# Keys of the first layer projected for two pairs at once, and the block between the loops in a finer order

## What was changed

In the first layer, the weights of two neighbouring key heads are loaded side by side and projected together, for two pairs; the units are reordered (`place`) so that the two pairs of a batch entry follow each other. The even unit of two projects the keys of both (`keyed`). The rounding and the remainder are written in two parts, lower partitions into the key tile of the first unit and upper ones into that of the second, and two transfers per half (`swap`) copy them within SBUF to the other 64 partitions. The scores wait for these transfers at steps 0 and 4. Odd units project queries alone, both halves through slot 0. The probability tiles are cut to the length they need, and the squares of the norm use other memory. In the block between the loops, the feed-forward goes by pieces of one (token group, hidden tile) instead of whole groups, the down products of one group stand between the next group's pieces, and the roots of groups 7 and 8 stand between Silus; norm.apply of group 7 moves from GpSimd to VectorE.

```diff
-        self.Kh0, self.Kl0 = ([sb(f"{n}{k}", [P, 512], F32R) for k in range(2)] for n in ("Kh0", "Kl0"))
+        self.K0 = [sb(f"K0{k}", [P, 2, 512], F32R) for k in range(3 if self.shared else 2)]
+        self.K1 = [sb(f"K1{k}", [P, 2, 512], F32R) for k in range(2 if self.shared else 1)]
         self.Qh1, self.Ql1 = (sb(n, [P, 512], F32R) for n in ("Qh1", "Ql1"))
-        self.Kh1, self.Kl1 = (sb(n, [P, 512], F32R) for n in ("Kh1", "Kl1"))
-        self.prob = [[sb(f"prob{h}{i}", [P, SEQ]) for i in range(4)] for h in range(2)]
+        self.prob = [[sb(f"prob{h}{i}", [P, (5 + i) * P]) for i in range(4)] for h in range(2)]
...
+    def place(self, u):
+
+        if self.shared:
+            return u // 4 * 2 + u % 2, u // 2 % 2
+        return u // 2, u % 2
+
+    def last_unit(self, p):
+        return p // 2 * 4 + 2 + p % 2 if self.shared else 2 * p + 1
+
+    def keyed(self, u):
+
+        return not self.shared or u % 2 == 0
+
+    def slot(self, u, m):
+
+        return m % 2 if self.keyed(u) else 0
+
+    def count_projections(self):
+
+        self.split_index, self.split_before = {}, {}
+        last = {}
+        for u in range(self.units):
+            for m in range(4):
+                if m % 2 == 0 and not self.keyed(u):
+                    continue
+                r = self.split_index[u, m] = len(self.split_index)
+                self.split_before[u, m] = last.get(self.slot(u, m))
+                last[self.slot(u, m)] = r
+
+    def projected(self, s, slot):
 
 
         u, t = (s + 6) // QT, s % QT
         if t not in (0, 2) or not 0 <= u < self.units:
             return ()
-        return ((u, 2), (u, 3)) if t == 0 else ((u, 0), (u, 1))
+        return tuple((u, m) for m in ((2, 3) if t == 0 else (0, 1))
+                     if (u, m) in self.split_index and self.slot(u, m) == slot)
 
     def split_count(self, u, m):
-        return 4 * u + m
+        return self.split_index[u, m]
+
+    def keys_of(self, u, half):
+
+        if half == 0:
+            return self.K0[u % (3 if self.shared else 2)]
+        return self.K1[u % 2 if self.shared else 0]
 
     def split_of(self, u, m):
-        if m == 0:
-            return self.Kh0[u % 2], self.Kl0[u % 2]
-        if m == 1:
-            return self.Qh0[u % 2], self.Ql0[u % 2]
-        return (self.Kh1, self.Kl1) if m == 2 else (self.Qh1, self.Ql1)
+        if m % 2 == 0:
+            k = self.keys_of(u, m // 2)
+            return k[:, 0, :], k[:, 1, :]
+        return (self.Qh0[u % 2][:], self.Ql0[u % 2][:]) if m == 1 else (self.Qh1[:], self.Ql1[:])
+
+    def split_parts(self, u, m):
+
+        if m % 2 == 0 and self.shared:
+            return tuple((rows, *(x[rows] for x in self.split_of(u + j, m)))
+                         for j, rows in enumerate((slice(0, D), slice(D, P))))
+        return ((slice(0, P), *self.split_of(u, m)),)
...
-        if self.nq == 2:
-            for twice in range(2):
-                sp.dma_start(raw[:, 1, twice * D:(twice + 1) * D], self.w_k[:, p * D:(p + 1) * D]).then_inc(loaded, 16)
+        if self.shared:
+            if p % 2 == 0:
+                sp.dma_start(raw[:, 1, :], self.w_k[:, p * D:(p + 2) * D]).then_inc(loaded, 16)
...
+    def swap(self, sp, u, half):
+
+        sp.wait_ge(self.split_lo, self.split_count(u, 2 * half) + 1)
+        low, high = slice(0, D), slice(D, P)
+        first, second = (self.keys_of(u + j, half).bitcast(F32) for j in range(2))
+        sp.dma_start(first[high, :, :], first[low, :, :]).then_inc(self.swapped, 16)
+        sp.dma_start(second[low, :, :], second[high, :, :]).then_inc(self.swapped, 16)
+
+    def swap_count(self, u, half):
+        return 32 * (u // 2 * 2 + half + 1)
+
     def sync(self, sp):
+        if self.shared:
+            for u in range(0, self.units, 2):
+                for half in range(2):
+                    self.swap(sp, u, half)
+                if u % 4 == 0:
+                    for p in (u // 2, u // 2 + 1):
+                        if p >= 2:
+                            sp.wait_ge(self.filled, self.fill["out", 2 * self.last_unit(p - 2) + 1] + 1)
+                            self.load_out(sp, p)
+                    for p in (u // 2 + 2, u // 2 + 3):
+                        if p < self.pairs:
+                            sp.wait_ge(self.w_ready, p - 1)
+                            self.load(sp, p)
+            return
...
-            p, b, k = u // BATCH, u % BATCH, (u // BATCH) % 2
-            part, half = 1 - m % 2, m // 2
+
+
+            p, b = self.place(u)
+            k, part, half, slot = p % 2, 1 - m % 2, m // 2, self.slot(u, m)
             tok = slice(b * SEQ + half * 512, b * SEQ + (half + 1) * 512)
-            if m == 0:
+            if half == 0:
                 wait(pe, self.w_ready, p + 1)
-            if half == 0:
-                wait(pe, self.split_lo, self.split_count(u, m) - 2 + 1)
-            elif u > 0:
-                wait(pe, self.maxed, 2 * (QT * u - 1) + m % 2 + 1)
-            else:
-                wait(pe, self.split_lo, self.split_count(u, m) - 2 + 1)
-            if m != 2:
-                e = (QT * (u - 1) - 2, QT * (u - 1) - 1, None, QT * u - 3)[m]
+            if half == 1 and u > 0:
+                wait(pe, self.maxed, 2 * (QT * u - 1) + slot + 1)
+            elif self.split_before[u, m] is not None:
+                wait(pe, self.split_lo, self.split_before[u, m] + 1)
+            if half == 0 or slot == 1:
+                e = QT * u - 3 if half == 1 else QT * (u - 1) - 2 + slot
                 if e >= 0:
                     self.wait_emptied(pe, self.fill["turn", e, 1, 1])
-            out = core.S[m % 2][:, 512:1024]
+            out = core.S[slot][:, 512:1024]
...
+                if self.shared:
+                    pe.wait_ge(self.swapped, self.swap_count(u, t // 4))
...
-            nc.scalar.activation(self.split_of(u, m)[0][:], core.S[m % 2][:, 512:1024], ACT.Copy)\
-                .then_inc(self.split_hi, 1)
+            for rows, hi, lo in self.split_parts(u, m):
+                part = nc.scalar.activation(hi, core.S[self.slot(u, m)][rows, 512:1024], ACT.Copy)
+            part.then_inc(self.split_hi, 1)
...
-            hi, lo = self.split_of(u, m)
             wait(dve, self.split_hi, self.split_count(u, m) + 1)
-            nc.vector.tensor_tensor(lo[:], core.S[m % 2][:, 512:1024], hi[:].bitcast(F32), ALU.subtract)\
-                .then_inc(self.split_lo, 1)
+            for rows, hi, lo in self.split_parts(u, m):
+                part = nc.vector.tensor_tensor(lo, core.S[self.slot(u, m)][rows, 512:1024], hi.bitcast(F32),
+                                               ALU.subtract)
+            part.then_inc(self.split_lo, 1)
...
+            for u in range(NF):
+                hide(u)
+            for c in range(1, 4):
+                for f in range(NF):
+                    hide(NF * c + f)
+                    down(c - 1, f)
+                    if c == 2 and f == 1:
+                        norm.turn(pe, 7)
+                down(c - 1, 3)
             norm.turn(pe, 8)
-            down(3)
-            pe.wait_ge(hidden, 4 * NF)
+            for k in range(4):
+                down(3, k)
...
+            first, second = range(0, 2), range(2, LANES)
             gate(0)
-            norm.square(act, 7)
+            norm.round(act, 5)
             gate(1)
+            norm.round(act, 6)
             gate(2)
+            norm.square(act, 7, first)
+            gate(3)
+            norm.square(act, 7, second)
+            gate(4)
+            gate(5)
             norm.root(act, 7)
-            norm.square(act, 8)
+            gate(6)
+            norm.square(act, 8, first)
+            gate(7)
+            norm.round(act, 7)
+            norm.square(act, 8, second)
+            gate(8)
             norm.root(act, 8)
-            norm.round(act, 7)
+            gate(9)
+            gate(10)
+            gate(11)
             norm.square(act, 9)
-            gate(3)
             norm.round(act, 8)
             norm.root(act, 9)
             norm.square(act, 10)
...
             norm.stats(dve, 7)
             multiply(0)
+            norm.rest(dve, 5)
             multiply(1)
+            norm.rest(dve, 6)
+            multiply(2)
+            multiply(3)
+            multiply(4)
             norm.variance(dve, 7)
+            multiply(5)
             add(0)
-            multiply(2)
             norm.scale(dve, 7)
+            norm.apply(dve, 7)
+            stats(0)
+            multiply(6)
+            multiply(7)
+            norm.rest(dve, 7)
+            multiply(8)
             norm.variance(dve, 8)
+            add(1)
             norm.scale(dve, 8)
-            add(1)
-            norm.rest(dve, 7)
+            multiply(9)
+            stats(1)
+            multiply(10)
+            multiply(11)
+            add(2)
+            stats(2)
+            norm.rest(dve, 8)
             norm.variance(dve, 9)
-            multiply(3)
-            add(2)
```

(97 more changed lines are left out.)

25 lines of the change are left out of this document (11 added, 14 removed).

## The computation

```python
def _L0_attn_ref(inputs, W_qkv, W_out):
    B, S, _ = inputs.shape                      # 2, 1024
    qkv = inputs @ W_qkv
    q = qkv[..., :Q_DIM].reshape(B, S, NUM_Q_HEADS, HEAD_DIM).transpose(0, 2, 1, 3)
    k = qkv[..., Q_DIM:Q_DIM + KV_DIM].reshape(B, S, NUM_HEADS, HEAD_DIM).transpose(0, 2, 1, 3)
    v = qkv[..., Q_DIM + KV_DIM:].reshape(B, S, NUM_HEADS, HEAD_DIM).transpose(0, 2, 1, 3)
    k = jnp.repeat(k, NUM_QUERIES, axis=1)
    v = jnp.repeat(v, NUM_QUERIES, axis=1)
    ...
    scores = jnp.einsum('bhqd,bhkd->bhqk', q, k) / math.sqrt(HEAD_DIM)
    scores = scores + bias[None]
    scores = jnp.where(causal[None, None], scores, -jnp.inf)
    attn = jax.nn.softmax(scores, axis=-1)
    out = jnp.einsum('bhqk,bhkd->bhqd', attn, v)
    out = out.transpose(0, 2, 1, 3).reshape(B, S, Q_DIM)
    return out @ W_out

def _L0_ffn_ref(x, w_gate, w_up, w_down):
    ...
    gate = jnp.einsum('bsd,hd->bsh', x, wg)
    up = jnp.einsum('bsd,hd->bsh', x, wu)
    h = jax.nn.silu(gate) * up
    return jnp.einsum('bsh,dh->bsd', h, wd)

x = x + _L0_attn_ref(_layernorm(x, axis=-1), L0_attn_W_qkv, L0_attn_W_out)
x = x + _L0_ffn_ref(_layernorm(x, axis=-1), L0_ffn_w_gate, L0_ffn_w_up, L0_ffn_w_down)
x = x + _L1_attn_ref(_layernorm(x, axis=-1), L1_attn_Wq, L1_attn_Wk, L1_attn_Wv, L1_attn_Wo, L1_attn_bo)
x = x + _L1_ffn_ref(_layernorm(x, axis=-1), ...)
```

## The kernel as it stood

| | before |
|---|---|
| median of 3 runs | 1430.23 us (1430.1 to 1431.82) |
| the profiled execution | 1430.9 us, its span 1429.0 us |
| TensorE (PE) busy | 1403.7 us, 98% |
| VectorE (DVE) busy | 1119.4 us, 78% |
| ScalarE (ACT) busy | 1071.8 us, 75% |
| GpSimd (POOL) busy | 639.9 us, 45% |
| granted TensorE clock, mean | 0.998 of full speed |
| load of 256 KB (x), issue to landing | 4.5 us |

### Its profile

How to read it: one execution, slowest core, us unless ns; L and a number is a source line. 1 busy time by engine, 2 the same in 40 slices (tenths; PEclk the granted TensorE clock), 3 DMA queues, 4 the chain that set the end, 5 groups by cost and what they waited for, 6 DMA issues and landing times. The chain is left out here.

```text
span 1429.0 us, 39320 instructions
## 1 busy us (share of the span) xinstructions
PE 1403.7 (98%) x14538; PEld 970.2 (68%) x14538; DVE 1119.4 (78%) x3001; ACT 1071.8 (75%) x2623; POOL 639.9 (45%) x924
## 2 busy tenths in 40 slices
PE   8999999999999999999999999998999999999997
PEld 7666766766666666766666666676667666666665
DVE  6777887887887887887887887767878878878885
ACT  5877777777777777777777777767777777777775
POOL 2344544544544544544444444443444445445443
PEclk9999999999999999999999999999999999999999
DMA  1000000000000000000000000100000000000001
GB/s 56 21 2 8 7 2 7 8 2 7 8 2 8 4 5 7 5 4 8 2 7 7 2 4 2 29 0 5 2 7 8 2 7 7 3 7 3 2 2 30
DMA packets 19581, 11.05 MB, mean 8 GB/s; under 512 B 7864, under 2 KB 19136, under 8 KB 19392
## 3 DMA queue, kind: packets, MB, share of 16 engines
q1 hardware_dynamic: 19392, 8.53, 2.2%
HBM read 7.48 MB, written 1.05 MB: 6 GB/s over the span
## 5 line engine op out<-in xcount | busy, mean ns | idle before, releaser
L407 POOL TENSOR_SCALAR a_prob<-a_prob,a_recip 128x128 f32<-128x128 f32 (+7 forms) x768 | 567.4, 752 | 699.8 <-DVE a_recip L688 698.8
L590 ACT ACTIVATE a_prob<-a_prob,a_neg_max 128x128 f32<-128x128 f32 (+7 forms) x768 | 595.2, 775 | 141.9 <-DVE a_neg_max L668 135.6
L668 DVE CUSTOM_DVE_ANT_0 a_prob<-scores,att_rel 128x128 f32<-128x128 f32 (+7 forms) x768 | 550.1, 754 | 119.7 <-PE scores L484 119.3
L528 PE MATMUL O<-a_PT,att_V 128*64 128x512 f32 (+3 forms) x2304 | 433.8, 498 | 0.0
L511 PEld LDWEIGHTS TP<-ident,a_prob 64*128 64x128 f32 x4040 | 249.2, 138 | 135.3 <-issue 127.7
L511 PE MATMUL TP<-ident,a_prob 64*128 64x64 f32 x4040 | 308.2, 230 | 1.0 <-POOL a_prob L407 0.7
L484 PE MATMUL scores<-a_Kh,a_Qh 64*128 64x512 f32 (+3 forms) x1152 | 287.2, 393 | 4.6 <-DVE a_Ql L656 2.8
L599 ACT ACTIVATE a_PT<-TP 128x128 f32<-128x128 f32 (+3 forms) x382 | 187.2, 490 | 104.6 <-PE TP L511 51.8
L484 PE MATMUL scores<-a_Kl,a_Qh 64*128 64x512 f32 (+3 forms) x1152 | 256.9, 345 | 0.0
L484 PE MATMUL scores<-a_Kh,a_Ql 64*128 64x512 f32 (+3 forms) x1152 | 251.8, 344 | 0.0
L528 PEld LDWEIGHTS O<-a_PT,att_V 128*64 128x64 f32 x2304 | 140.3, 136 | 161.4 <-issue 114.6
(11 more groups left out here) (125 smaller groups left out, 1603.8 us busy)
## 6 DMA issues: line engine op xcount, KB each, us to landing
x<-L_attn_inputs SPq DMA_DIRECT2D x4, 256.0 KB, 4.5
att_raw<-L_attn_W_qkv SPq DMA_DIRECT2D x16, 64.0 KB, 2.6
att_raw<-L_attn_W_qkv SPq DMA_DIRECT2D x32, 32.0 KB, 1.9
att_w_o<-L_attn_W_out SPq DMA_DIRECT2D x16, 64.0 KB, 2.1
out<-x SPq DMA_DIRECT2D x1, 1024.0 KB, 5.1
a_wv<-L_attn_W_qkv SPq DMA_DIRECT2D x1, 512.0 KB, 5.2
a_wv<-L_attn_Wv SPq DMA_DIRECT2D x1, 512.0 KB, 3.6
att_raw<-L_attn_Wq SPq DMA_DIRECT2D x8, 64.0 KB, 2.0
```

Source lines behind the costliest of these rows:

```text
L407: nc.gpsimd.tensor_scalar(p, p, self.recip[:, h, e % 4:e % 4 + 1], 0.0, ALU.mult, ALU.add)\
L528: mm = nc.tensor.matmul(core.O[h * D:(h + 1) * D, lo:512], self.V[:, b * QT + k, j * D:(j + 1) * D], self.PT[g][:, h, k, lo:512], start=(k ...
L590: nc.scalar.activation(p[:, 0:nk], p[:, 0:nk], ACT.Exp, bias=self.neg_max[:, h, e % 4:e % 4 + 1], scale=-1.0, accum_out=self.row_sum[:, h, ...
L668: nc.vector.tensor_tensor_reduce(out=self.prob[h][s % 4][:, 0:nk], in0=core.S[h][:, 0:nk], in1=self.rel[:, SEQ - nk:SEQ], scale=-slope / 8 ...
```

## Expected

TensorE, busy 861.65 of 865 us, was taken to bound the first attention loop. Sum: 1430.2 - 25.6 (projections) + 3 (bunched splits) - 1.5 (block between the loops) = 1406 us, range 1401 to 1414.

## Timing with the edit

The edit cost 0.85% of the run time.

The changed kernel takes 1443.83 us (median of 4 runs, 1441.82 to 1445.65) against 1431.03 us before (4 runs), ratio 1.0085 with a 95% interval of 1.0073 to 1.0097: 12.8 us slower. The profiled execution has a span of 1441.8 us against 1429.0 us.

The account below looks back on a forecast made before the run.

Parts of the forecast that it names:

- TensorE bounds the first loop, so what leaves it leaves the time: First attention loop: TensorE is busy 861.65 of 865 us, so work removed from it shortens the time unless a new wait comes.
- 32 projections at 0.80 us, 25.6 us, all on the path: First attention loop: 32 of 64 key projections go, each holding TensorE for 0.80 us, a gain of 25.6 us.
- The bunched splits cost 0.1 us at each of 32 places, 3 us: Behind each shared projection, rounding and remainder come bunched, 1.27 us more; 0.1 us allowed at 32 places, 3 us.
- The transfers hide: The 64 added 256 KB transfers inside SBUF land within 4.5 us; keys are needed some 10 us after the split.
- The block between the loops wins 1.5 us: Between the loops, the finer order can win about 2 us, two more ScalarE table loads may cost part; 1.5 us taken.
- The second loop is unchanged: Second attention loop: no change, with no term in the sum.
- The strongest way to a slower kernel: 1 us at each of 32 halves, 1436 us: Transfers or bunched splits land late, TensorE stands 1 us or more at 32 halves, about 1436 us; chance of slower 0.04.

## Looking back

### Why the prediction was wrong

The forecast was 1406 us, in a range of 1401 to 1414 us, with 4% for slower; the kernel takes 1443.8 us.

The main cause of the slower time: a shared key projection is rounded on ScalarE and completed with its remainder on VectorE in two operations of 64 partitions each, where one of 128 did it. A unit (a pair of heads and a batch entry, eight steps of 128 queries) does so in its step 0 when it projects keys, and the projection's bank S[0] becomes free 1.1 us later. TensorE needs just that bank one step later for a turned probability tile, and before the change 0.2 us of slack lay there. With each split done in one operation, and the same projections and transfers, the kernel fell from 1443.8 to 1425.3 us (one head in each of these units then has the wrong keys, at the same work). With the two-operation split of the second half's keys alone put on the kernel before, it rose from 1430.3 to 1488.9 us, 1.2 us in each of the 48 units of both loops.

Point by point:

- *TensorE bounds the first loop, so what leaves it leaves the time.* This held for half of the removed work. The first loop had 3.4 us of idle time in 865 us, but that says only that TensorE is the last to arrive, not by how much. Where the projection left at step 2, ahead of an odd unit (one that projects queries alone), the time came off. Where it left at step 0 of odd units, a chain of the output product, its addition, a reciprocal and the query's remainder on VectorE takes 2.49 us up to the same bank, against 2.65 us before, and the unit stayed at 27.0 us. That this wait holds the odd unit is shown in part: with both halves of its queries projected into the other bank, S[1], the unit fell to 26.6 us, but the next unit rose from 27.4 to 28.2 us by a wait for S[1], and the kernel took 1447.9 us.
- *32 projections at 0.80 us, 25.6 us, all on the path.* This term was mis-sized. Even with the splits in one operation a pair of units takes 53.3 instead of 54.0 us: 0.7 us for two projections, some 11 us in the loop. Of the 0.80 us each, 0.1 us return as a longer change from the output product to the turned tiles: with the projection between them they start 1.68 us apart, without it 0.98 us, so 0.70 us are freed.
- *The bunched splits cost 0.1 us at each of 32 places, 3 us.* This is the step that failed. At the 16 places of step 0 it was 1.1 to 1.2 us each, 17 to 19 us; at the 16 of step 2 nothing: with one operation at step 0 alone the kernel took 1426.7 us, and with one at both 1425.3 us. The price of the operations, 1.27 us, was right (measured 1.3 us, of which 1.1 us reach the end of the chain); what was not read was the slack behind it, though the trace before has it: the remainder ends at 417.85 us and TensorE writes the bank at 418.06 us.
- *The transfers hide.* In the running loop they do: with all 64 of them in place and each split in one operation, a pair of units took 53.3 us against 54.0 us before. At the start nothing lies ahead of them. The first scores waited 6.35 instead of 1.41 us, and TensorE's clock fell to half; the start costs 7.5 us, and taking the transfers out of the first four steps gave 3.6 us back, with the clock still at half for a while.
- *The block between the loops wins 1.5 us.* It won 2.1 us by the trace, and with this block alone in the kernel before 1427.8 against 1431.0 us were measured.
- *The second loop is unchanged.* Its code is, but it takes 0.9 us more, with TensorE's clock at half for 3.4 us in its first steps.
- *The strongest way to a slower kernel: 1 us at each of 32 halves, 1436 us.* (By its own terms 1435.1 us: 1430.2 + 32 - 25.6 - 1.5.) Of its two mechanisms the bunched splits were the right one, and were given a chance of 4%. They struck at 16 places; the rest came from the start and from the projections that gave nothing.

From the kernel before, in us: start +7.5; 31 units +6.5 (per pair of units -0.7 for the projections and +1.15 for the splits); block -2.1; low clock in the second loop +0.9. Together 12.8.

### What to carry to other kernels

An engine that is busy 99% of a loop may have next to no slack behind it: before work is taken from it, or a chain on its helpers is made longer, look at the stretch between two waits and ask when the other engines would have been ready; here 0.2 us of slack stood against a chain 1.1 us longer. Work split over half the partitions cost the same time twice (684 ns on 64 partitions, 678 ns on 128), so one operation on all partitions, with the copies left to transfers, is worth a try before two on halves; no kernel with right results was measured that way here. A transfer that hides in a steady loop is bare in its first turn.

### What the runs showed of the hardware

- A copy of 256 KB within SBUF took 3.6 us from issue to landing (median of 64), against 4.4 us for the load of that size from HBM; with 10% of the transfer engines busy in the loop, TensorE had no wait for a transfer between 60 and 890 us.
- The half clock came after quite different idle times ahead of the loop. The profiles have a mean of 0.51 of the full clock from 42 to 56 us with 6.35 us of idle time, 0.76 with 5.22 us (one split operation) and 0.63 with 2.73 us (no transfer): a longer wait did not always mean a longer low clock.
- The end of the same program can differ by the clock. Behind the last step of the second loop the changed kernel takes 34.8 us, and the one with one split operation 36.5 us; in about the same last stretch the granted clock is 0.82 and 0.68. The kernel whose first steps wait for no transfer also takes 36.5 us there. What decides it is not shown.

```profile
1424.20:1441.20 17.00, 11.78 (x86) 10.70 (x85) 7.85 (x28) 5.36 (x15) 1.40 (x5) 0.82 0.22 63
```

```profile
1406.00:1423.00 17.00, 12.95 (x73) 12.03 (x71) 7.16 (x27) 5.13 (x14) 0.28 (x2) 0.68 0.22 63
```
